# All five compute lists of an adaLN block kernel put in newly planned orders, with one GpSimd step in another form

## What was changed

The lists of PE, VectorE, ScalarE and GpSimd are put in other orders in all three stages; the list of DMA issues stays. In stage 1 more of the first samples are written out step by step (PE's loop begins at slot 4 instead of 1, GpSimd's at 7 instead of 4, ScalarE's at 2 instead of 7). The PSUM banks are given out anew, and the waits follow the new sharing and orders: `conv` now shares a bank with `inner_to_tokens` and waits for the moments of the sample before instead of its `inner_rows`. `keep_residual` on GpSimd becomes a tensor-tensor sum with the column spread over the row, where it was a tensor-scalar sum. Five of the PE's `keep_warm` matmuls are dropped (one at the start, four in stage 3). In stage 3 GpSimd's `probs2` follows the VectorE by one slot instead of two in the loop, and the first `keys_values` are spread between them. The other steps keep their instructions. The diff, without the step-by-step lists:

```diff
                 v = v.rearrange("p (a b) -> p a b", a=shape[0])
             return v
 
-        hn_ps = bank(7, T)
+        hn_ps = bank(5, T)
         p_ps = bank(1, IC, T)
         gate_ps = bank(3, IC, T)
-        conv_ps = bank(4, IC, T)
-        hT_ps = bank(2, TT, I)
-        y_ps = bank(4, TT, D)
-        yT_ps = bank(5, T)
-        out_ps = bank(6, T)
+        conv_ps = bank(0, IC, T)
+        hT_ps = bank(0, TT, I)
+        y_ps = bank(6, TT, D)
+        yT_ps = bank(7, T)
+        out_ps = bank(4, T)
         x1_ps = bank(1, TT, D)
-        n2_ps = bank(5, T)
+        n2_ps = bank(7, T)
         s_ps = bank(2, HC, T)
-        v_ps = bank(5, TT, D)
-        pT_ps = bank(0, TT, HS)
-        av_ps = bank(7, HG, S)
-
-        moda_ps = bank(2, 2, NS)
-        modb_ps = bank(0, 4, NS)
+        v_ps = bank(3, TT, D)
+        pT_ps = bank(5, TT, HS)
+        av_ps = bank(6, HG, S)
+
+        moda_ps = bank(4, 2, NS)
+        modb_ps = bank(2, 4, NS)
         slot_ps = bank(6, S)
-        fc_ps = bank(6, D)
-        key_ps = bank(0, HS)
-        outm_ps = bank(2, D)
-        bias_ps = bank(5, 6)
-
-        q_ps_of = [bank(n, T) for n in (2, 6, 1, 4)]
-        o_ps = bank(5, NS, S)
-        oT_ps = bank(5, 2, P)
-        eT_ps = bank(0, T)
...
             def residual_bias(b):
-                wait(pool, ev["x1_ok"], b)
...
             def keep_residual(b):
                 wait(pool, ev["x1_ok"], b + 1)
-                nc.gpsimd.tensor_scalar(xres[:, b, :], x1[:, :], gate_bias[:, 1, b:b + 1], None,
+                nc.gpsimd.tensor_tensor(xres[:, b, :], x1[:, :], gate_bias[:, 1, b:b + 1].broadcast_to([P, T]),
                                         ALU.add).then_inc(ev["x1_kept"], 1)
...
             def slot(t):
                 if exists(t - 1):
                     keep_residual(t - 1)
+                if exists(t + 1):
+                    inner_root(t + 1)
                 if exists(t):
-                    inner_root(t)
-                if exists(t - 1):
-                    row_root2(t - 1)
+                    row_root2(t)
+                if exists(t + 1):
+                    residual_bias(t + 1)
                 if exists(t + 5):
                     row_root(t + 5)
-                if exists(t + 1):
-                    residual_bias(t + 1)
 
             def lead():
                 row_root(0)
@@ -435,32 +434,47 @@
                 row_root(3)
                 inner_root(0)
                 row_root(4)
-                row_root(5)
                 residual_bias(0)
-                keep_residual(0)
-                residual_bias(1)
                 inner_root(1)
                 row_root2(0)
+                keep_residual(0)
+                row_root(5)
+                residual_bias(1)
+                inner_root(2)
...
             def slot(t):
+                if exists(t + 1):
+                    gate_tanh(t + 1)
+                if exists(t - 3):
+                    exponentials(t - 3)
+                if exists(t - 2):
+                    modulated_rows2(t - 2)
+                if exists(t - 4):
+                    prob_copy(t - 4)
+                if exists(t + 2):
+                    projected(t + 2)
+                if exists(t - 4):
+                    value_copy(t - 4)
                 if exists(t):
                     inner_rows(t)
-                if exists(t - 4):
-                    value_copy(t - 4)
                 if exists(t + 3):
                     modulated_rows(t + 3)
                 if exists(t):
                     mlp_in(t)
-                if exists(t - 2):
-                    exponentials(t - 2)
-                if exists(t + 2):
-                    gate_tanh(t + 2)
-                if exists(t - 1):
-                    modulated_rows2(t - 1)
-                if exists(t + 3):
-                    projected(t + 3)
-                if exists(t - 3):
-                    prob_copy(t - 3)
...
             def norm_to_features(b):
                 wait(pe, ev["n1_ok"], b + 1)
-                wait(pe, ev["hn_ok"], b)
+                wait(pe, ev["pT_ok"], b - 6)
...
             def inner_to_tokens(b):
                 wait(pe, ev["h_ok"], b + 1)
-                wait(pe, ev["exp_ok"], b - 2)
-                if first(b):
-                    pe.wait_ge(ev["out_m_ok"], 1)
...
             def conv(b):
                 pe.wait_ge(taps_in[b % 2], P // CG * 16 * (b // 2 + 1))
-                wait(pe, ev["ys_ok"], b)
+                wait(pe, ev["sth_ok"], b)
...
             def scores(b):
-                wait(pe, ev["sth_ok"], b + 3)
                 wait(pe, ev["h2_ok"], b + 1)
+                wait(pe, ev["exp_ok"], b)
                 for c in range(HC):
...
             def slot(t):
+                if exists(t + 2):
+                    in_product(t + 2)
                 if exists(t - 2):
                     norm2_to_features(t - 2)
                 if exists(t - 1):
@@ -963,148 +998,180 @@
                 if exists(t):
                     inner_to_tokens(t)
                     inner_product(t)
+                if exists(t - 4):
+                    values(t - 4)
                 if exists(t - 1):
                     residual_to_tokens(t - 1)
+                if exists(t - 2):
+                    scores(t - 2)
+                if exists(t + 2):
+                    gate(t + 2)
                 if exists(t + 3):
                     norm_to_features(t + 3)
-                if exists(t - 2):
-                    scores(t - 2)
-                if exists(t - 4):
-                    values(t - 4)
                 if exists(t):
                     project_out(t)
-                if exists(t + 2):
-                    gate(t + 2)
-                if exists(t):
                     inner_to_features(t)
+                if exists(t - 4):
+                    attend(t - 4)
+                if exists(t + 1):
+                    conv(t + 1)
                 if exists(t - 3):
                     prob_to_tokens(t - 3)
-                if exists(t + 1):
-                    conv(t + 1)
-                if exists(t - 4):
-                    attend(t - 4)
...
             def slot2(t):
+                if exists(t - 2):
+                    values2(t - 2)
                 if exists(t - 3):
                     outputs2(t - 3)
                 if exists(t - 2):
                     probs2_to_rows(t - 2)
                 if exists(t + 1):
                     scores2(t + 1)
-                if exists(t - 1):
-                    values2(t - 1)
...
             keep_warm(3, 6)
             scores2(0)
-            scores2(1)
-            keep_warm(1, 0)
-            scores2(2)
-            values2(0)
-            keep_warm(3, 0)
-            scores2(3)
-            probs2_to_rows(0)
-            values2(1)
-            for t in range(3, 15):
+            for t in range(0, 12):
                 slot2(t)
+            values2(10)
...
             def gated_conv(b):
                 wait(dve, ev["conv_mm"], b + 1)
                 wait(dve, ev["outa_mm"], b)
+                wait(dve, ev["gsilu_ok"], b + 1)
+                wait(dve, ev["y_mm"], b)
...
             def slot(t):
+                if exists(t + 1):
+                    inner_aggregate(t + 1)
                 if exists(t - 2):
-                    normal_rows2(t - 2)
+                    normal_probs(t - 2)
+                if exists(t + 4):
+                    normal_rows(t + 4)
+                if exists(t):
+                    row_moments2(t)
+                    row_aggregate2(t)
                 if exists(t - 1):
-                    mlp_silu(t - 1)
-                if exists(t):
-                    gated_conv(t)
-                if exists(t - 5):
-                    mask_heads(t - 5)
-                if exists(t - 3):
-                    reciprocal(t - 3)
-                if exists(t - 1):
-                    residual(t - 1)
-                if exists(t):
-                    inner_moments(t)
-                    inner_aggregate(t)
-                if exists(t - 3):
-                    normal_probs(t - 3)
-                if exists(t + 1):
-                    gate_silu(t + 1)
-                if exists(t - 1):
-                    row_moments2(t - 1)
-                    row_aggregate2(t - 1)
-                if exists(t - 2):
-                    maximum(t - 2)
-                    biased_maximum(t - 2)
+                    maximum(t - 1)
                 if exists(t + 5):
                     row_aggregate(t + 5)
-                if exists(t + 4):
-                    normal_rows(t + 4)
-                if exists(t - 2):
-                    exp_bias(t - 2)
                 if exists(t + 6):
                     row_moments(t + 6)
-                if exists(t - 5):
-                    add_heads(t - 5)
+                if exists(t - 1):
+                    biased_maximum(t - 1)
+                    exp_bias(t - 1)
+                if exists(t):
+                    normal_rows2(t)
```

(317 more changed lines are left out.)

342 lines of the change are left out of this document (161 added, 181 removed).

## The program it belongs to

```python
mod = (silu(c) @ wmod).reshape(16, 6, 1, 128)
sa, ca, ga, sb, cb, gb = mod.unbind(1)      # ga, gb: size at least 0.25, sign kept
h = layernorm(x) * (1 + ca) + sa
x = x + ga * attn(h)          # gated causal grouped convolution (4 taps) and an MLP, 128 -> 256 -> 128
h = layernorm(x) * (1 + cb) + sb
x = x + gb * ffn(h)
...
def attn(h):
    p, gate = split(h @ in_proj_w.T);  h = conv(p) * silu(gate)
    m = silu(layernorm(h) @ fc_w.T + fc_b) @ cproj_w.T + cproj_b
    return (m + h) @ out_w.T
def ffn(x):                   # 16 heads of 8 features, 16 slots, 16 experts
    o = slot_query + mha(slot_query, x, x)          # slots read the tokens
    u, g = silu(norm(o) @ e_W1 + e_b1), silu(norm(o) @ e_Wg + e_bg)
    o = o + (u * g) @ e_W2 + e_b2                   # one expert per slot
    return mha(x, o, o)                             # tokens read the slots
```

## Baseline

| | before |
|---|---|
| median of 3 runs | 231.1 us (230.93 to 233.02) |
| profiled execution | 231.82 us, span 230.0 us |
| busy share of the span: PE, VectorE, ScalarE, GpSimd | 94%, 77%, 56%, 42% |
| PE busy from 0 to 160 us (stage 1) | 153.9 us, idle 6.1 us |
| PE busy from 160 to 180 us (mostly stage 2) | 19.6 us |
| VectorE busy from 190 to 220 us (stage 3) | 29.8 us |

### One profiled run, no edit

One profiled execution on the slowest core, in us unless ns is written; L12 is line 12 of the kernel. 1 busy time (PEld: TensorE's weight loads), 2 busy tenths in 40 slices (PEclk: granted clock), 3 DMA queues, 4 the chain that ended last, 5 costly groups with the idle time before them and its releaser, 6 DMA issues.

```text
span 230.0 us, 5500 instructions
## 1 busy us (share of the span) xinstructions
PE 216.5 (94%) x1910; PEld 171.5 (75%) x1910; DVE 177.9 (77%) x634; ACT 129.9 (56%) x328; POOL 95.9 (42%) x172
## 2 busy tenths in 40 slices
PE   8999989999999999999989998999999779999984
PEld 8887667787898898898879686766736657877762
DVE  2775878987988988987876788754484399999981
ACT  2246166457548457547646464678666345676661
POOL 3313636553743653553351455200100346567640
PEclk9999999999999999999999999999999999999998
DMA  6699989847955756955950999200000001111112
GB/s 217 212 330 370 362 309 321 310 182 255 326 210 198 261 213 219 353 195 197 358 186 29 284 226 343 111 0 4 1 0 3 3 0 45 49 47 60 58 46 68
DMA packets 16155, 40.03 MB, mean 174 GB/s; under 512 B 1792, under 2 KB 3968, under 8 KB 14592
## 3 DMA queue, kind: packets, MB, share of 16 engines
q1 hardware_dynamic: 16128, 39.69, 50.0%
HBM read 20.71 MB, written 2.10 MB: 99 GB/s over the span
## 4 chain that ended last, share of the span: by engine, by line
PE 55%; DVE 19%; POOL 9%; DMA 5%; ACT 5%; issue 4%; SPq 1%; ACTq 0%; POOLq 0%; DVEq 0%
PE ps L770 44%; PE ps L773 12%; DVE work L1676 4%; DVE prob L1630 4%; DVE work L1662 3%; DMA x_in<-x_tok 3%; DMA sw<-setup_w 2%; POOL xres L408 2%; POOL rsh L387 2%; POOL xres L394 2%; DVE xres L1686 2%; DVE work L1681 1%; ACT work L528 1%; DVE work L1353 1%; SPq L339 1%
## 5 line engine op out<-in xcount | busy, mean ns | idle before, releaser
L770 PE MATMUL ps<-work,sw 128*128 128x256 f32 x192 | 48.9, 387 | 0.4 <-DVE work L1273 0.4
L773 PE MATMUL ps<-sw,work 128*128 128x128 f32 x258 | 42.2, 276 | 3.0 <-ACT val L550 1.4
L773 PEld LDWEIGHTS ps<-sw,work 128*128 128x128 f32 x258 | 31.4, 141 | 13.2 <-ACT work L528 4.1
L770 PEld LDWEIGHTS ps<-work,sw 128*128 128x128 f32 x192 | 34.0, 190 | 6.5 <-issue 2.1
L528 ACT ACTIVATE work<-ps,rsh 128x128 f32<-128x128 f32 x32 | 10.0, 364 | 31.5 <-POOL rsh L387 31.3
L394 POOL TENSOR_TENSOR xres<-xres,gate_bias 128x256 f32<-128x256 f32 x16 | 10.0, 622 | 42.2 <-DVE work L1353 42.2
L387 POOL TENSOR_TENSOR rs<-ve,half_neg 128x2 f32<-128x2 f32 x33 | 23.4, 708 | 2.6
L479 POOL TENSOR_TENSOR work<-work 128x512 f32<-128x512 f32 x16 | 16.9, 1059 | 14.5 <-DVE work L1681 14.4
L770 PE MATMUL ps<-w,sw 128*32 128x256 f32 (+1 forms) x384 | 21.5, 348 | 0.8 <-ACT work L528 0.7
L385 POOL TENSOR_TENSOR ve<-mv,eps 128x2 f32<-128x2 f32 x33 | 6.6, 199 | 35.5 <-DVE mv L1259 28.4
L770 PE MATMUL ps<-prob_t,work 128*128 128x256 f32 x64 | 17.7, 400 | 2.1 <-ACT prob_t L716 0.9
(11 more groups left out here) (135 smaller groups left out, 480.1 us busy)
## 6 DMA issues: line engine op xcount, KB each, us to landing
w<-p SPq DMA_DIRECT2D x64, 257.5 KB, 2.7
w<-e_w SPq DMA_DIRECT2D x6, 1024.0 KB, 6.6
wg<-e_wg SPq DMA_DIRECT2D x4, 1024.0 KB, 5.1
out<-xres SPq DMA_DIRECT2D x16, 128.0 KB, 1.7
w<-e_w SPq DMA_DIRECT2D x1, 1280.0 KB, 8.5
xres<-x_feat SPq DMA_DIRECT2D x2, 512.0 KB, 5.8
xres<-x_feat SPq DMA_DIRECT2D x1, 1024.0 KB, 7.9
x_in<-e_b SPq DMA_DIRECT2D x4, 256.0 KB, 5.2
```

What stands on the lines that cost most here:

```text
L770: return nc.tensor.matmul(dst, lhs, rhs, start=first, stop=last)
L773: return nc.tensor.transpose(dst, src, ident)
```

## A guess before measuring

The prediction took PE to bound the middle of stage 1 and VectorE stage 3, with gains only at the ends: 2.5 + 1.0 = 3.5 us off 231.1 gives 227.6 us, with a range of 222.5 to 232.0 us.

## Timing with the edit

The edit hardly moved the run time (+0.42%).

The changed kernel takes 232.63 us (median) against 231.68 us before, in runs side by side; the ratio is 1.0042, with a 95% interval of 1.0022 to 1.0061. It is slower by about 0.4%, where 227.6 us was forecast. The profiled execution took 232.54 us with a span of 230.7 us (before 231.82 and 230.0 us). Ratios compare fast executions alone: one that took over 1.5% longer than the fastest of its kernel counts in the median but not in the ratio (1 of 22 here, and 4 of 12 of the changed kernel with its dropped matmuls put back), so a median and its ratio needn't agree.

What follows compares the result with a forecast made beforehand.

Steps and rivals of the forecast that it cites:

- The step that failed: Start of stage 3: dropping four keep_warm matmuls was to bring at most a few tenths of a us.
- The two other terms: Gains of 2.5 us at the two ends of stage 1 and 1.0 us in stage 3, 3.5 us in all.
- The ends of stage 1: Where samples fill and leave the pipeline: keep_residual at 0.62 us and the root first; 2.5 us won for both ends.
- Stage 3's own order: Stage 3: with probs2 a slot earlier, about 1 us of VectorE's waits for outputs (3.0) and scores (1.5) should go.
- The rival that was named: Stage 1: conv's wait for VectorE's moments costs PE 0.3 us in 16 samples, 4.8 us, giving 232.4 us; no separate chance.

## Afterwards

### Why the prediction was wrong

**The main cause.** The kernel is 0.4% slower because the change dropped four `keep_warm` matmuls (matmuls whose results nothing uses) from the start of stage 3. Without them PE's granted clock falls there from 1.00 to 0.50, from 2.4 to 1.2 GHz, for some 7 us, and VectorE, which bounds that stage, waits for scores. From its first to its last row maximum stage 3 took 37.4 us instead of 35.8. The kernel before with only the five `keep_warm` matmuls removed (those four and one in the lead, the steps ahead of stage 1's loop) became 0.9% slower (1.0088, 1.0067 to 1.0108), and its stage 3 took 37.7 us. The changed kernel with the five put back needed 35.6 us for stage 3 and 0.9987 of the time before (0.9961 to 1.0013). The stage lengths come from one profile each; the mean granted clock of all executions agrees, with a median of 0.982 in the changed kernel and 0.997 before.

The Trainium skill, page "TensorE: Matmul & The Clock Gate", section "What's actually happening", says of the clock that "the default state is throttled, and activity releases the throttle". The traces agree on what activity does: the clock of PE's stretches was at one of two levels or between them where it changed, it fell behind a stretch with 0.90 us of work in 2.00 us, and it came back while PE worked without a gap. A throttled default doesn't show in them, since the clock was 1.00 from the first 2 us on.

**The step that failed.** The prediction priced the four matmuls as work: dropping them would "bring at most a few tenths", and it had no term for the clock. The profile before shows them at no cost, since PE still waited 0.68 and 0.32 us for VectorE right behind them; what they did was to hold the clock. The sign of this term was wrong, and its size was 1.6 us, 1.9 us in the kernel before without the five. The full clock of the profile before (1.00 in the stretches up to 220 us) was taken as given, though the kernel before held it with these matmuls.

The two other terms fell short as well. 3.5 us were to be won, 2.5 at the ends of stage 1 and 1.0 in stage 3; instead the span grew by 0.7 us: stage 3 began 1.3 us earlier, took 1.6 us longer from its first maximum to its last, and 0.4 us longer from there to the end.

**The ends of stage 1.** 2.5 us were expected from both together. GpSimd's `keep_residual` fell from 935 to 635 ns in the mean, as forecast, GpSimd's share of the chain fell from 9% to 1%, and PE's idle time up to 160 us from 6.1 to 3.3 us. But stage 3 began only 1.3 us earlier in the changed kernel's profile, 182.3 instead of 183.6 us, and all of that comes from the end where the samples leave: the last sample's residual starts 0.3 us earlier, and from there to the first maximum of stage 3, stage 2 included, it is 36.6 us instead of 37.6. The end where the samples fill the pipeline gave nothing, as the fifth sample's residual starts at 56.92 us before and after. The first residual starts 0.8 us later, 26.4 instead of 25.6 us, and the next four samples only win that back. Part of the idle time turned into matmuls at half clock: in the lead, where PE now reaches a setup load early and waits 0.41 us for it, the clock fell to 0.50 from about 14 to 17 us, and the first sample's convolution began at 17.22 us instead of 15.56. How much of the gain is the new form of `keep_residual` and how much the orders wasn't tested. In six profiles of kernels with the new orders stage 3 began between 1.3 us earlier and 0.8 us later than before.

The Trainium skill, page "Trainium Kernel Development and Optimization", section "Performance Expectations", calls matmul busy time a bad metric for the distance to the roofline, because matmuls are pipelined. The lead shows another reason in rows: from 14 to 16 us PE was busy 2.00 of 2.00 us both before and after, with a clock of 1.00 and of 0.50.

**Stage 3's own order.** 1 us was expected from `probs2` following a slot earlier. It brought nothing on the whole: with the clock held, stage 3 took 35.5 to 35.6 us from first to last maximum in three kernels with the new orders, 35.8 before, but from the last maximum to the end all six took 10.9 to 11.0 us, where the old order took 10.6. VectorE's largest wait for outputs stayed 1.8 us.

**The rival that was named** (slower because `conv` waits for VectorE's moments) didn't occur: in the middle of stage 1 PE stayed busy 20.00 of 20 us, and no wait of PE for those moments stands among its waits. That the time lies near the 232.4 us given for this rival is chance.

**What was checked and fell.** That PE's scores of the fourth sample now stand behind the first transposition of probabilities isn't the cause: with the old order there, but without the matmuls, the clock fell at about 187 us instead of 184, VectorE's wait moved to the next sample, and stage 3 took 38.0 us.

**What stays open.** With the five matmuls back the kernel is still no faster than before by more than the noise. Two losses show in single profiles of stage 1. The lead ran at half clock in five of the six profiles of kernels with the new orders, also in two of the three in which its dropped matmul was back. In the order before, a lead at half clock cost nothing, since the first sample's residual started at 25.6 us with and without it; in the new orders it started between 26.0 and 28.1 us. What decides the lead's clock in an execution wasn't found.

The other loss is the last sample's taps (the copies of `p` by DMA that feed the convolution). They now have 6.0 us from their source to the convolution instead of 12.4, and PE waited 1.46 and 2.07 us for them in two of the kernels with the matmuls back; these two took 120.6 and 121.2 us from the first residual to the last, the other four 119.2 to 119.3. With the five matmuls back, and the expert biases that follow the taps loaded only once these had landed, this wait was gone, but the first residual started at 27.1 us in that profile, and the time was 0.9989 (0.9957 to 1.0021). What the taps are worth in time isn't shown. Put together from the least disturbed of these stretches, a kernel with the new orders would have a span of 26.0 + 119.3 + 36.6 + 35.6 + 11.0 = 228.5 us. By this estimate from single profiles it gains 1.5 us on the 230.0 before, and still not the 3.5 us that were forecast.

### What to carry to other kernels

Matmuls that compute nothing may hold the clock for those that do: before one is dropped, look at PE's granted clock in its stretch with and without it, not at its duration. A planner of orders that prices each matmul by one fixed duration would see these matmuls as waste, and a shorter plan that leaves PE gaps can then run slower. When an engine's idle time shrinks, compare when marker steps start, since busy time also grows when the clock falls; the span cut at such steps shows which term of a forecast came out and which didn't.

### What the runs showed of the hardware that was not expected

The granted clock halved behind quite short gaps: in the changed kernel PE's longest idle time between 180 and 184 us was 1.10 us, in a stretch with 0.90 us of work in 2.00, and by 185 us the clock was down; in the kernel before, with 1.45 us of work in the same 2.00 us and gaps of up to 0.68 us in what followed, it stayed at 1.00. One gap or one stretch doesn't tell where it falls, though. With the five matmuls put back into the changed kernel, PE had a gap of 1.08 us and this stretch, and the clock stayed at 1.00:

```profile
186.00:188.00 2.00, 0.92 (x9) 1.00 0.00 0
```

In the changed kernel with only the taps put ahead, PE had gaps of 1.10 and 1.95 us, and the clock fell at about 189.7 us, when PE had been at work again since 188.4. In the lead of the changed kernel with the matmuls back and the scores ahead the clock fell at about 13 us, though PE's recorded gaps since it began at 1 us were 0.17 and 0.26 us.

The price at the lower level stands in the timelines: four matmuls of 128x256 in float32 took 1.88 us instead of 1.13, and 2.07 us in the kernel before without the five matmuls.
